# Interleaving the next chunk's Q, K, V projections with the mixing of the current chunk

### What does this kernel compute?

```python
xn = _layernorm(x, axis=-1)                     # x: 4 x 2048 x 2048
s = _L0_attn_ref(xn, ...)
g = _silu(_L0_ffn_ref(xn, W1, W2, W3))
x = x + s * g
...
# inside _L0_attn_ref
q = (hidden_states @ Wq.T + bq).reshape(b, s, H, D).transpose(0, 2, 1, 3)
k = (hidden_states @ Wk.T + bk).reshape(b, s, HKV, D).transpose(0, 2, 1, 3)
v = (hidden_states @ Wv.T + bv).reshape(b, s, HKV, D).transpose(0, 2, 1, 3)
...                                             # rotary embedding, repeat of k and v
qp = _softmax_kernel(q, rand_matrix)            # norm, projection, sin and cos
kp = _softmax_kernel(k, rand_matrix)
kv = jnp.einsum('bhsf,bhsd->bsfd', kp, v)       # per token: no sum over s
out = jnp.einsum('bhsf,bsfd->bhsd', qp, kv)
return out.reshape(b, s, HID) @ Wo.T + bo
```

### What does the change do?

The loop that wrote all jobs of the next chunk ahead of the mixing is split into a load (`emit_p1g`), matmuls (`emit_p1t`) and copies (`p1a_ops`). Ahead of the mixing of the current chunk only the loads of jobs 0 and 1 and the matmuls of job 0 remain (with `full=True`, for the very first chunk, jobs 1 to 4 follow as before). In step `ts` of the mixing, the copies of job `ts` stand behind the sines, and the matmuls of job `ts + 1` and the load of job `ts + 3` behind DVE's products. DVE's sums over v (`emit_p3m`), the transposes and their copy move one step later, behind the next step's wrap.

```diff
+    def emit_p1t(blk, c, ji):
...
+        blk.tensor(p1t)
+        if ji + 2 < 6:
+            emit_p1g(blk, c, ji + 2)
...
+    def emit_p1_main(blk, c, full=False):
+        evts[c] = {}
+        emit_p1g(blk, c, 0)
+        emit_p1g(blk, c, 1)
+        emit_p1t(blk, c, 0)
+        if full:
+            for ji in range(1, 5):
+                blk.scalar(lambda a, ji=ji: p1a_ops(a, c, ji - 1))
+                emit_p1t(blk, c, ji)
...
                 blk.vector(p2wrap)
+
+                if ts > 0:
+                    emit_p3m(blk, ts - 1)
...
                     sin_slot_prev[ts] = st["sin"]
+                    if ts > 0:
+                        p4te_ops(a, ts - 1)
+                    if nxt is not None:
+                        p1a_ops(a, nxt, ts)
                 blk.scalar(p2sin)
 
-                def p3(v, ts=ts, st=st):
+                def p3a(v, ts=ts, st=st):
+                    tk.wait(v, DVE, tk.tok("dv"))
                     tk.wait(v, DVE, tk.tok("dbg"), pool_prev[0])
                     tk.wait(v, DVE, st["sin"])
-                    tk.wait(v, DVE, evt.get((4, ts)), evt.get((5, ts)))
...
                     a_done[ts] = tk.tok("dv")
...
+                blk.vector(p3a)
+
+                if nxt is not None:
+                    emit_p1t(blk, nxt, ts + 1)
 
                 def p3p(g, ts=ts, st=st):
                     tk.wait(g, "pl", a_done[ts])
...
                 blk.gpsimd(p3p)
                 pool_prev[0] = tk.tok("po")
-                mix_toks[ts] = (tk.tok("dv"), tk.tok("po"))
+                pool_mix_tok[ts] = pool_prev[0]
...
+            emit_p3m(blk, NT - 1)
+
+            def p4te3(a):
+                p4te_ops(a, NT - 1)
+            blk.scalar(p4te3)
         pT_free[1] = p4_free[0]
```

More of the change, by code:

```diff
@@ L326, in emit_casts @@
             ), "dwe", 16)
-    def emit_p1_main(blk, c):
-        evt = evts[c] = {}
-        prev_sts = stss.get(c - 1)
[L331 to L378, removed]
@@ new lines, in emit_p1g, with p1g @@
+    def emit_p1g(blk, c, ji):
+        evt = evts[c]
+        wd, bs, ob, oc = jobs[ji]
+        buf, sem = (WA, "dwa") if ji % 2 == 0 else (WB, "dwb")
+        def p1g(g, buf=buf, sem=sem, wd=wd, oc=oc, ji=ji, evt=evt):
+            tk.wait(g, "pl", wcons[sem])
+            tk.inc(g.dma_start(
+                bass.AP(buf, 0, [[8192, 128], [1, 8192]]),
+                bass.AP(wd, oc * 128 * 8192, [[8192, 128], [1, 8192]]),
+            ), sem, 16)
+            evt[("w", ji)] = tk.tok(sem)
+            emit_casts(g)
+        blk.gpsimd(p1g)
@@ new lines, in emit_p1t, with p1t @@
+    def emit_p1t(blk, c, ji):
+        evt = evts[c]
+        wd, bs, ob, oc = jobs[ji]
+        buf, sem = (WA, "dwa") if ji % 2 == 0 else (WB, "dwb")
+        def p1t(t, ji=ji, buf=buf, bs=bs, oc=oc, sem=sem, evt=evt):
+            tk.wait(t, "pe", evt[("w", ji)], pT_free[0], pT_free[1],
+                    feat_prev[0], p1_last[0])
+            for ts in range(NT):
+                bank = P[ts % 4]
+                if (ji - 1, ts) in evt:
+                    tk.wait(t, "pe", evt[(ji - 1, ts)])
+                t.matmul(bank[:, :], ONES[:, :], bs[:, oc * 512:(oc + 1) * 512],
+                         start=True, stop=False)
+                last = None
+                for k in range(NDT):
+                    last = t.matmul(
+                        bank[:, :],
+                        XNT[:, k * t_chunk + ts * 128: k * t_chunk + (ts + 1) * 128],
+                        buf[:, k * 512:(k + 1) * 512],
+                        start=False, stop=(k == NDT - 1))
+                evt[("mm", ji, ts)] = tk.inc(last, "pe")
+            wcons[sem] = tk.tok("pe")
+        blk.tensor(p1t)
+        if ji + 2 < 6:
+            emit_p1g(blk, c, ji + 2)
@@ new lines, in p1a_ops @@
+    def p1a_ops(a, c, ji):
+        evt = evts[c]
+        prev_sts = stss.get(c - 1)
+        wd, bs, ob, oc = jobs[ji]
+        tk.wait(a, ACT, tk.tok("dbg"))
+        for ts in range(NT):
+            bank = P[ts % 4]
+            tk.wait(a, ACT, evt[("mm", ji, ts)])
+            if prev_sts is not None:
+                tk.wait(a, ACT, prev_sts[ts]["tr"], prev_sts[ts]["mx"])
+            evt[(ji, ts)] = tk.inc(a.copy(
+                bass.AP(ob, ts * 1024 + oc * 512, [[NT * 1024, 128], [1, 512]]),
+                bank[:, :]), "ac")
@@ L428, in build_program @@
                 emit_ln_chunk(blk, XBAT, 0, [pT[0]], pT_free, sqf_attn)
-                emit_p1_main(blk, 0)
+                emit_p1_main(blk, 0, full=True)
                 emit_p1_tail(blk, 0, None)
@@ L563, in build_program, with emit_p3m, p3m, p4tr @@
         HSPL = 4
+        nxt = ac + 1 if ac + 1 < n_ac else None
+        pool_mix_tok = {}
+        mixdv = {}
+        def emit_p3m(blk, ts2):
+            def p3m(v, ts2=ts2):
+                tk.wait(v, DVE, tk.tok("dv"))
+                tk.wait(v, DVE, evt.get((4, ts2)), evt.get((5, ts2)))
+                vfull = bass.AP(VB, ts2 * HKV * DH, [[NT * HKV * DH, 128], [1, 1024]])
+                for hp in range(0, HSPL, 2):
+                    tk.wait(v, DVE, tk.tok("dv"))
+                    for hh, tmp in ((hp, TMP1), (hp + 1, TMP2)):
+                        abb = bass.AP(ROWS, 96 + hh * 8, [[160, 128], [1, 8], [0, 128]])
+                        ins = v.tensor_tensor(tmp[:, :], vfull, abb, op=ALU.mult)
+                    tk.inc(ins, "dv")
+                    for w in (512, 256):
+                        tk.wait(v, DVE, tk.tok("dv"))
+                        for tmp in (TMP1, TMP2):
+                            ins = v.tensor_tensor(tmp[:, :w], tmp[:, :w],
+                                                  tmp[:, w:2 * w], op=ALU.add)
+                        tk.inc(ins, "dv")
+                    tk.wait(v, DVE, tk.tok("dv"))
+                    for hh, tmp in ((hp, TMP1), (hp + 1, TMP2)):
+                        msl = bass.AP(SBf, MIX_OFF + ts2 * HQL * DH + hh * 128,
+                                      [[SBW, 128], [1, 128]])
+                        ins = v.tensor_tensor(msl, tmp[:, 0:128],
+                                              tmp[:, 128:256], op=ALU.add)
+                    tk.inc(ins, "dv")
+            blk.vector(p3m)
+            mixdv[ts2] = tk.tok("dv")
+            mix_toks[ts2] = (mixdv[ts2], pool_mix_tok[ts2])
+            def p4tr(t, ts2=ts2):
+                tk.wait(t, "pe", *mix_toks[ts2])
+                tk.wait(t, "pe", pT_free[1] if ts2 == 0 else None, p4_free[0])
+                ins = None
+                for h in range(HQL):
+                    ins = t.transpose(
+                        pT[1][:, h * 128:(h + 1) * 128],
+                        bass.AP(SBf, MIX_OFF + ts2 * HQL * DH + h * 128,
+                                [[SBW, 128], [1, 128]]),
+                        IDENT[:, :])
+                sts2[ts2]["p4tr"] = tk.inc(ins, "pe")
+            blk.tensor(p4tr)
@@ L564, in build_program, with p4te_ops @@
+        def p4te_ops(a, ts2):
+            tk.wait(a, ACT, sts2[ts2]["p4tr"])
+            p4_free[0] = tk.inc(a.copy(
+                bass.AP(MIXT, arow0 + ts2 * 128,
+                        [[HQL * t_batch, 128], [t_batch, HQL], [1, 128]]),
+                bass.AP(pT[1], 0, [[1024, 128], [128, HQL], [1, 128]])), "ac")
         with BLK() as blk:
```

### What did one profiled run look like?

The page is one execution under the profiler, slowest core; times in us unless marked ns, Lnnn a source line. Parts: engine busy times, 40 slices in busy tenths (PEclk is TensorE's granted clock), DMA queues, the critical chain, the costliest instruction groups (busy, mean ns, idle before and its releaser), DMA issues.

```text
span 3834.8 us, 27720 instructions; the slowest of 8 cores (3806.9 to 3834.8 us)
## 1 busy us (share of the span) xinstructions
PE 2074.7 (54%) x9426; PEld 950.5 (25%) x9600; DVE 1187.1 (31%) x3436; ACT 793.0 (21%) x876; POOL 501.1 (13%) x587
## 2 busy tenths in 40 slices
PE   0533431216203530200949999835992999953787
PEld 0211110112001210100524444302341444420333
DVE  1030138820783148687021111140002121114000
ACT  2204211251115211310242222200004222210000
POOL 1000024300440024244000000000000000000000
PEclk9865665557655765655979999957995999985899
DMA  9999998378929595001314444466533444466543
GB/s 138 137 126 131 150 127 102 51 125 111 125 28 133 86 126 71 1 0 19 69 61 158 154 176 176 148 130 202 179 131 117 157 176 162 161 174 134 181 165 132
DMA packets 134090, 472.73 MB, mean 123 GB/s; under 512 B 11584, under 2 KB 93504, under 8 KB 97600
## 3 DMA queue, kind: packets, MB, share of 16 engines
q0 software_dynamic: 41152, 361.90, 46.9%
q1 hardware_dynamic: 50432, 75.50, 6.9%
q10 hardware_dynamic: 42368, 33.56, 3.5%
HBM read 589.55 MB, written 142.61 MB: 191 GB/s over the span
## 4 chain that ended last, share of the span: by engine, by line
PE 48%; DVE 15%; DMA 14%; ACT 8%; another core or an unknown queue 8%; issue 3%; POOL 2%; ACTq 0%; DVEq 0%; POOLq 0%; SPq 0%
PE p L929 12%; PE p L934 11%; PE p L1138 11%; PE p L357 7%; DVE TMP L648 5%; DMA U<-S 4%; PE p L775 3%; DMA XBb<-XBAT 3%; DVE U L1025 2%; DMA WA<-WKT 2%; DMA XBa<-XBAT 2%; DVE TMP L659 2%; PE p L403 2%; DVE TMP L664 1%
## 5 line engine op out<-in xcount | busy, mean ns | idle before, releaser
L648 DVE SCALAR_TENSOR_TENSOR TMP<-QP,KP 128x128 bf16<-128x128 bf16 x1024 | 228.0, 288 | 409.0 <-ACT KP L626 396.9
L709 PE MATMUL pT<-IDENTs,SBf 128*128 128x128 bf16 x128 | 15.0, 290 | 597.0 <-POOL SBf L693 597.0
L955 DVE TENSOR_TENSOR U<-GT,p 128x512 bf16<-128x512 bf16 x128 | 88.1, 688 | 754.9 <-ACT GT L947 754.9
L1138 PE MATMUL p<-WA,U 128*128 128x512 bf16 x1004 | 232.8, 388 | 136.8 <-DMA U<-S 118.3
L947 ACT ACT_TABLE_LOAD x128 | 164.2, 1283 | 683.0 <-PE p L934 677.7
L929 PE MATMUL p<-XNT,WA 128*128 128x512 bf16 x1002 | 233.8, 384 | 15.4 <-DMA W3A<-W3Bd 14.4
L934 PE MATMUL p<-XNT,W3A 128*128 128x512 bf16 x1004 | 230.4, 379 | 1.1
L929 PE MATMUL p<-XNT,WB 128*128 128x512 bf16 x1004 | 230.4, 379 | 1.0
L934 PE MATMUL p<-XNT,W3B 128*128 128x512 bf16 x1002 | 229.6, 379 | 1.2
L1138 PE MATMUL p<-WB,U 128*128 128x512 bf16 x1004 | 226.4, 381 | 6.0 <-DMA WB<-W2Bd 4.9
L683 POOL TENSOR_TENSOR PSCR<-VB,ROWS 128x1024 bf16<-128x1024 bf16 x64 | 141.0, 2204 | 438.3 <-DVE TMP L648 431.4
(11 more groups left out here) (160 smaller groups left out, 2859.4 us busy)
## 6 DMA issues: line engine op xcount, KB each, us to landing
W1Bd<-W1T POOLq DMA_DIRECT2D x32, 1024.0 KB, 97.2
W3Bd<-W3T POOLq DMA_DIRECT2D x32, 1024.0 KB, 68.4
W2Bd<-W2T POOLq DMA_DIRECT2D x32, 1024.0 KB, 88.7
WA<-W1Bd POOLq DMA_DIRECT2D x32, 1024.0 KB, 5.9
W3A<-W3Bd POOLq DMA_DIRECT2D x32, 1024.0 KB, 8.4
WB<-W1Bd POOLq DMA_DIRECT2D x32, 1024.0 KB, 6.1
W3B<-W3Bd POOLq DMA_DIRECT2D x32, 1024.0 KB, 8.3
WA<-W2Bd POOLq DMA_DIRECT2D x32, 1024.0 KB, 5.2
```

The source lines that it names most:

```text
L648: ins = v.scalar_tensor_tensor(ATMP[:, j * 128:(j + 1) * 128], qsl, 1.0 / 64.0, ksl, op0=ALU.mult, op1=ALU.mult, accum_out=ROWS[:, 96 + h ...
L955: upt[("gate", a_)] = tk.inc(v.tensor_tensor(U[:, a_ * t_chunk:(a_ + 1) * t_chunk], GT[:, (a_ % 2) * 512:(a_ % 2) * 512 + t_chunk], pl_[:, ...
L1138: last = t.matmul(bank[:, :], U[:, a_ * t_chunk + ts * 128: a_ * t_chunk + (ts + 1) * 128], buf[:, al * 1024 + dc * 512: al * 1024 + (dc + ...
```

### What were the times without the change?

| what | before |
|---|---|
| time, two runs | 3827.84 and 3965.61 us (median 3896.72) |
| profiled execution, its time | 3836.72 us |
| its span (slowest core) | 3834.8 us |
| spans of the eight cores | 3806.9 to 3834.8 us |
| PE busy | 2074.7 us (54%) |
| DVE busy | 1187.1 us (31%) |
| ACT busy | 793.0 us (21%) |
| POOL busy | 501.1 us (13%) |
| mean granted TensorE clock, slowest core | 0.764 |

### Faster or slower?

Change in run time: -8.0%.

The changed kernel takes 0.9202 of the time of the kernel before, 95% interval 0.9165 to 0.9239; of about 3830 us that is about 3525 us, 305 us less. The profiled execution took 3519.64 us; its span is 3518.1 us, 316.7 us less than that of the profiled execution before.

The account below looks back on a forecast made before the run. Boundaries were bound by a chain across engines (about 190 instead of 298 us, 108 less), capped by transfers: 88 us average over three, 265 us. From about 3830 us this gave 3565 us, range 3510 to 3650.

Parts of the forecast that it names:

- The chain that was added up: At each chunk boundary: 34 + 92 + 34 + 15 = 175 us, about 190 with hand-offs, against 298: 108 us less.
- the cap by transfers: Period 734 to 1155 us: DMA busy 315 of 421, so at most 106 us saved, less in the first; 88 average.
- the last chunk's mixing stays as it is: Last chunk of the attention: its mixing, like the output projection and the FFN, was to stay unchanged.
- The fear that did not come true: Boundary steps: tile landing not overlapped, 50 + 17 + 23 us each, four 360 not 298, kernel about 4015; slower 0.02.

### Why was the prediction right?

A chunk's projection is six jobs, each with one weight tile; its mixing is four steps of 128 tokens. A boundary is the stretch from the first matmul of job 0 to the first matmul of job 5 of the next chunk, and there are three. Forecast were 3565 us, 3510 to 3650; measured were about 3525 us.

**The main cause: two stages that stood one behind the other now run together.** Before, the sines that open the mixing of a chunk stood on ScalarE behind the copies of the next chunk's projection. At the first boundary PE's five jobs took from 433 to 590 us, and the four steps of the mixing lay between 542 us (first sine) and 728 us (last transposes), although DVE had been idle, waiting for that sine, since 433 us. With one job per step the stretch from the first to the sixth job falls from 300.8, 298.2 and 300.4 us to 194.1, 197.4 and 192.2 us, together 315.6 of the 316.7 us by which the span fell. With the jobs put back ahead of the mixing, and the later sums kept, these stretches were 284.6, 285.4 and 284.4 us and the kernel took 3777.46 us.

**The chain that was added up was the one that came; how close the sum fell is partly luck.** The prediction added two jobs, four of GpSimd's passes with two more jobs between them, and DVE's last products, 175 us, and took about 190 us with hand-offs. Measured were 192 to 197 us, at the end of which PE waits 6 to 13 us for the sixth tile. With half the casts that wait was gone and the stretch was 188 us in each of the three boundaries, while the jobs still started 45 us apart: the chain of engines sets it. Piece by piece, in the first boundary, the jobs took 32.6 and 34.7 us where 34 and 34 were taken, the products 15.5 us (15), the four passes 85 us (92), and the hand-offs, which are load issues, transposes and copies, about 21 us (15): the last two errors cancel.

**The step that was mis-sized: the cap by transfers.** The prediction said that a boundary cannot gain more than the transfers' idle time in its period, 106 us in the second period and less in the first, and so took 88 us as the mean of the three instead of the chain's 108 us; it was 315.6 / 3 = 105.2 us, and this is why the kernel came out faster than forecast. Two things were wrong with it. It gave no figure for the third period, which has the most idle time: transfers were busy 0.83, 0.75 and 0.70 of the periods of 426, 421 and 419 us (from 308, 734 and 1155 us), so 72, 105 and 126 us were idle, 101 us on average. And the cap was laid on each period by itself, as if all its casts had to land before its end. They need not: nothing in the attention waits for a cast, only the tiles queue behind them (with half the casts the kernel before waited about 14 us for a tile instead of 32), so a rest slides into the next period. The periods, each from one sixth job to the next, became 110, 100 and 103 us shorter, the first by more than its own 72 us. Over all three the windows show it, before and then after:

```profile
core 6: us, PE busy (x) PEld busy (x) DVE busy (x) ACT busy (x) POOL busy (x), PEclk, DMA share, GB/s
308.00:1574.00 1266.00, 373.03 (x1872) 176.09 (x1900) 610.39 (x2157) 316.87 (x360) 291.40 (x277) 0.62 0.76 101
```

```profile
core 4: us, PE busy (x) PEld busy (x) DVE busy (x) ACT busy (x) POOL busy (x), PEclk, DMA share, GB/s
308.00:1260.00 952.00, 379.01 (x1896) 176.10 (x1896) 556.52 (x2158) 286.93 (x339) 270.75 (x277) 0.66 0.99 131
1260.00:1488.00 228.00, 31.29 (x222) 18.62 (x223) 181.71 (x687) 44.35 (x54) 75.12 (x65) 0.56 0.11 16
```

Before, transfers were busy 0.76 of 1266 us, 962 us, and 304 us were idle; after, they are busy 0.99 of 952 us, and 0.11 of the following 228 us. The change used up just about all the idle time there was. Yet the idle time was not the reason for the gain: with half the casts in both kernels the change still brought 267.9 us (3650.14 against 3382.26).

**A small step that was wrong: that the last chunk's mixing stays as it is.** DVE's sums were moved behind the next step's wrap in every chunk, and the next step's sine now runs beside them. The last chunk, which has no jobs to interleave, went from 236.1 to 227.7 us. With the sums put back into their own step and the jobs left interleaved, the kernel took 0.9313 instead of 0.9202 of the time before: about 42 us. Of these, 27 us are in the boundaries, where the sine and two table loads then stood between the transposes and the copies that the next job waits for, and 9 us in the last chunk; the rest is spread over the other stretches.

**The fear that did not come true:** that a tile's landing would be added to each step. A load is issued two jobs ahead. The tile of the fifth job was issued at 504.58 us, landed 67.5 us later, and its job began 71.7 us after the issue; the tile of the sixth job took 73.9 us, and only that job waits for its tile, 10.27, 13.30 and 6.27 us.

### What carries over to other kernels?

When two stages stand one behind the other only because one engine's instructions are written in that order, add up the new chain across all engines, step by step, and lay the transfers beside it as a cap over the whole stretch, not over each piece: work that nobody waits for slides on. The DMA share in the windows of both kernels tells how much cap is left. Here little is left, 0.01 of the stretch: the next gain should need a shorter chain and fewer bytes at once, which no run tried together.

### What did the runs show of the hardware that was not expected?

GpSimd and DVE slow one another down in these multiplications. In the changed kernel GpSimd's first pass of a boundary, while DVE waited, took 464.97 to 483.67 us, 18.7 us; its last pass, beside DVE's sums, 588.83 to 612.03 us, 23.2 us. The same multiplication on GpSimd's timeline, in the first and in the last pass:

```profile
464.97 1.91 POOL L739 TENSOR_TENSOR PSCR<-VB,ROWS 128x1024 bf16<-128x1024 bf16 x1
...
588.83 2.82 POOL L739 TENSOR_TENSOR PSCR<-VB,ROWS 128x1024 bf16<-128x1024 bf16 x1 [15.47 <-DVE TMP L721]
```

And DVE's two multiplications, on its timeline, while GpSimd waited for a job (in the kernel before, beside GpSimd's pass, the pair took 4.06 us):

```profile
455.35 2.36 DVE L591 TENSOR_TENSOR TMP<-VB,ROWS 128x1024 bf16<-128x1024 bf16 x2
```

Over the whole kernel GpSimd's busy time fell from 501.1 to 473.6 us and DVE's from 1187.1 to 1133.7 us with the same number of instructions. The later place of the sums does not explain this: with the sums put back GpSimd was busy 471.2 us and DVE 1153.2 us. What it does go with is the interleaving, in which each of the two often works while the other waits. In the last chunk, which has no jobs, the later sums only moved the slowdown. A step there was DVE's products 15.1, its sums 17.3, its preparation of the next sine 10.3 and the sine 3.6 us, 46.4 us from 1678.71 us on; in the changed kernel it is products 15.2, preparation 18.9 and sums 9.4 us, 43.5 us from 1363.12 us on. What left the step is the sine.

The Trainium skill, "SBUF — State Buffer", section "SBUF: two separate sides", says that a DVE operation with two SBUF inputs and a GpSimd operation that reads SBUF take one shared pair of ports in turn, and that the later one waits for the whole of the other. The trace agrees as to the direction, 1.91 against 2.82 us and 2.36 against 4.06 us; that it is a lock and not a division of bandwidth, no run here shows.
